# Four recurrent and mixture layers on one core: gate products of the prologue and the order of the last three chunks rearranged

## Chip, core and metric

The kernel runs on one core of one Trainium2 chip. The metric is device time in microseconds of one execution. Five engines appear: TensorE (PE, with its weight loads as PEld), VectorE (DVE), ScalarE (ACT), GpSimd (POOL) and SyncE (SP), which issues most DMA transfers.

## What is computed

Input x is 32 sequences of 128 time steps with 128 features; cond has 128 features per sequence. Four layers follow each other, each added to its input:

```python
# L0: GRU with a per-sequence term from cond
vz, vr, vh = video @ C_z + b_z, video @ C_r + b_r, video @ C + b
z = sigmoid(x_t @ W_z + h @ U_z + vz)
r = sigmoid(x_t @ W_r + h @ U_r + vr)
h = (1 - z) * h + z * tanh(x_t @ W + r * h @ U + vh)
# L1: shared expert + top 2 of 8 experts, gates from sigmoid(x @ router_w.T + t_bias)
out = (shared(x) + sum_e gate_e * (gelu(x @ rw1_e.T) @ rw2_e.T)) / 3
# L2: adapter of rank 8, made per sequence from cond (layernorm, W1, gelu, W2)
mid = gelu(x @ base_down + (x @ a2) @ b2.T)
out = mid @ base_up.T + (mid @ b1) @ a1.T
# L3: plain RNN
h = tanh(x_t @ Wx + b + h @ Wh)
```

## The kernel before

Features lie on the 128 partitions, and time is cut into 16 chunks of 8 steps (256 columns, `CB`, 32 per step). The layers are pipelined over chunks: in iteration c the GRU (L0) works on chunk c step by step, the experts (L1) on chunk c-1 and in part c-2, the adapter (L2) on c-2, and the RNN (L3) on chunk c-3, one RNN step per GRU step. Every engine has one instruction stream whose order is written out by hand; semaphores join them. `slot_a` and `slot_b` say what each engine does in the two gaps of a GRU step. Iterations 0 to 4 are written out, 5 to 14 are a hardware loop, 15 is written out (`run_iterations`). None of these is touched, save a part of iteration 0.

**Prologue.** SP issues in order: the first part of `gru` (cond, the cond weights `G_C`, biases), `xin[0]`, the rest of `gru` (`G_W:G_END`: gate weights W and recurrent weights U) in one transfer with the semaphore `s_gru`, `xin[1]`, the RNN start, `ada`, four parts of `w2`, `moe` (L225 to L233). ACT loads `cond` and `const`. TensorE zeroes five PSUM banks with products of a zero tile `filler` (L341), then makes the three cond products (L347) with filler products between them (`keep_warm`, L334: 512 columns that add zero to a bank), and transposes the layernorm output (L356). DVE runs a layernorm on cond (L986 to L994; its power is POOL's L284), then adds the biases to the cond products (vterm, L1000), then makes `gate_lo` (L1003), the low half of the gate weights, from `gate_hi` (ACT, L830). ACT prefills the gate banks with vterm (L817, L822). POOL makes `x_lo` (L274) and `u_scaled` (L288, L289, semaphore `u_ready`). Float32 products with x are split in two f32r halves: a "high" product with both halves of the weights (L367) and a "low" one (L374). L663 to L669 add W x of chunk 0 into the banks of r, h and z: nine f32r matmuls; each GRU step then adds U h with float32 matmuls (L680, L682, L687), which the profile shows as two each. The first step's `setup` runs `router_terms` (L362) and the adapter's hidden product (L441) in its gaps.

**End.** After iteration 15, L693 to L802 (TensorE), L943 to L973 (ACT) and L1239 to L1279 (DVE) are written out. They finish chunk 15 of the experts (products `up_high`, `up_low`, `moe_down`, `shared_down`), chunks 14 and 15 of the adapter and chunks 13 to 15 of the RNN. `step(chunk, k)` is one RNN step (L594), followed by its tanh on ACT (L905). `gate_steps` is the chain of 14 small DVE operations that makes the top 2 gates (L1062 to L1105), at whose end the gates are turned (L1047) and go through DRAM to `gates_wide`, which `gate_hidden` multiplies into `hid` (L1118). For chunk 15 a part of the gates is widened by ACT (`widen`, L930) and turned by TensorE (`gates_by_row`, L516). Chunk 15 of the adapter is worked in two groups of 16 sequences (`low_rank_group`, `whole_group`, `add_group`, `gelu_mid_group`). `rnn_input` (L598) opens an RNN chunk.

Of the kernel before, what the change touches and what calls it, by code (L numbers as in the profile page):

```python
# [32 lines left out]
def recurrent_stack_kernel(nc, x_t, gru_pack, cond_nat, moe_pack, ada_pack, w2_pack, const_pack, out_t):  # L33
# [4 lines left out]
    with ctx:  # L38
# [6 lines left out]
        def sem(name):  # L45
            return ctx.enter_context(nc.semaphore(name))
# [59 lines left out]
        s_cond_w, s_gru, s_cond, s_moe, s_ada, s_const, s_h30 = (  # L106
            sem(n) for n in ("cond_weights_loaded", "gru_loaded", "cond_loaded", "moe_loaded",
# [48 lines left out]
        def cols(s, n=1):  # L156
            return slice(s * B, (s + n) * B)
# [31 lines left out]
        WARM = {0: ((0, 3), (2, 4), (1, 2), (1, 2), (1, 2), (0, 2), (0, 2), (1, 3)),  # L189
# [34 lines left out]
        def _(sp):  # L224
            sp.dma_start(gru[:, 0:G_W], gru_pack[:, 0:G_W]).then_inc(s_cond_w, 16)  # L225
            sp.dma_start(xin[0][:, :], x_t[:, 0:CB]).then_inc(x_loaded[0], 16)
            sp.dma_start(gru[:, G_W:G_END], gru_pack[:, G_W:G_END]).then_inc(s_gru, 16)
# [42 lines left out]
        def _(pool):  # L270
# [16 lines left out]
            pool.wait_ge(s_gru, 16)  # L287
# [38 lines left out]
        def _(pe):  # L326
# [19 lines left out]
            for n in range(3):  # L346
                last = mm(ps_b[:, n * B:(n + 1) * B], gru[:, G_C + n * 128:G_C + (n + 1) * 128],  # L347
                          gru[:, G_COND:G_COND + B], start=(n == 0), stop=True, skip_group_check=True)
                if n < 2:
                    keep_warm(1)  # L350
            last.then_inc(v_mm, 1)
            keep_warm(1)
# [4 lines left out]
            keep_warm(2)  # L357
# [74 lines left out]
            def setup(c, s, slot):  # L432
# [3 lines left out]
                if (c, s, slot) == (0, 0, 0):  # L436
                    router_terms()
                if (c, s, slot) == (0, 0, 1):

                    pe.wait_ge(c_ready, 1)  # L440
                    mm(ps_c[:, 0:B], ada[:, A_W1:A_W1 + D], adah[:, 0, :], start=True, stop=True).then_inc(h2_mm, 1)  # L441
# [224 lines left out]
            project_z(-1, 1)  # L666
            project_low_r(-1, 1)
            project_low_h(1)
            project_low_z(1)  # L669

            def iteration(h, p):
                c = 2 * h + p
                for s in range(ST):
                    before = hist[p][:, cols(s - 1)] if s else hist[1 - p][:, cols(ST - 1)]
                    if has(c, 0):
                        if isinstance(c, int) and c * ST + s == 0:
                            pe.wait_ge(h_zero, 1)
                            pe.wait_ge(u_ready, 2)
                        need(pe, h_ready, c * ST + s)
                        mm(ps_rh[p][:, cols(s)], gate_u(0), before, start=False, stop=True,  # L680
                           skip_group_check=True).then_inc(r_mm, 1)
                        mm(ps_z[p][:, cols(s)], gate_u(1), before, start=False, stop=True,  # L682
                           skip_group_check=True).then_inc(z_mm, 1)
                    slot_a(h, p, c, s)
                    if has(c, 0):
                        pe.wait_ge(rh_ready, c * ST + s + 1)
                        mm(ps_rh[p][:, CB + s * B:CB + (s + 1) * B], gate_u(2), rh[:, :], start=False, stop=True,  # L687
                           skip_group_check=True).then_inc(c_mm, 1)
# [26 lines left out]
            up_low(UP_BANKS[0], 1, 5).then_inc(rw1_mm, 1)  # L715
            pe.wait_ge(logit_ready, c)
            up_high(ps_c, 0, 0)
            pe.wait_ge(hid_ready, 2 * c - 2)
            moe_down(2)
            moe_down(3).then_inc(moe_mm, 1)  # L720
            pe.wait_ge(n_prefilled, LAST)
            step(LAST - 2, 1)
# [4 lines left out]
            u_and_down(c, slice(0, CB))  # L727
            step(LAST - 2, 3)
            up_high(UP_BANKS[1], 0, 6)
            up_high(UP_BANKS[1], 1, 7)  # L730
            add_low_rank(c, um_ready, 1, pre_mm)
# [4 lines left out]
            up_high(ps_b, 0, 2)  # L736
            up_high(ps_b, 1, 3)
            v_and_up(c)
            up_low(ps_b, 0, 2)
            up_low(ps_b, 1, 3).then_inc(sw3_mm, 1)  # L740
            step(LAST - 2, 5)
            pe.wait_ge(wide_ready, 1)
            gates_by_row()
            add_low_rank(c, vm_ready, 0, ada_mm)
            step(LAST - 2, 6)
# [3 lines left out]
            step(LAST - 2, 7)  # L749
# [12 lines left out]
            step(LAST - 1, 2)  # L762
# [18 lines left out]
            step(LAST - 1, 3)  # L781
            add_group(0, DOWN_BANKS, 1, um_group, pre_group)
            whole_group(1, DOWN_BANKS, A_DOWN, x1)
            add_group(1, DOWN_BANKS, 1, um_group, pre_group)
            step(LAST - 1, 4)
            step(LAST - 1, 5)
# [3 lines left out]
            step(LAST - 1, 6)  # L790
            add_group(0, ADD_BANKS, 0, vm_group, ada_group)
            whole_group(1, ADD_BANKS, A_UP, mid)
            add_group(1, ADD_BANKS, 0, vm_group, ada_group)
# [11 lines left out]
        def _(act):  # L805
# [147 lines left out]
            step(LAST - 2, 3)  # L953
            act.wait_ge(gates_ready, c)
            widen().then_inc(wide_ready, 1)
            gelu_mid(c)
            step(LAST - 2, 4)
            gelu_hidden(c, 1)
            step(LAST - 2, 5)
            step(LAST - 2, 6)  # L960
            step(LAST - 2, 7)
# [3 lines left out]
            for k in range(1, 6):  # L965
                step(LAST - 1, k)
            gelu_mid_group(0)
            gelu_mid_group(1)
            step(LAST - 1, 6)
            step(LAST - 1, 7)  # L970
# [5 lines left out]
        def _(dve):  # L976
# [4 lines left out]
            def ln(ins):  # L981
# [10 lines left out]
            assert ln_count[0] == LN_VAR  # L992
            dve.wait_ge(ln_pow, 1)
# [5 lines left out]
            dve.wait_ge(v_mm, 1)  # L999
            v.tensor_tensor(vterm[:, :, :], ps_b[:, 0:3 * B].rearrange("p (n b) -> p n b", b=B),  # L1000
                            gru[:, G_B:G_B + 3].unsqueeze(2).broadcast_to([128, 3, B]), ALU.add).then_inc(v_ready, 1)
# [240 lines left out]
            gate_hidden(c, 0)  # L1242
            gate_hidden(c, 1)
            gate_steps(c, range(0, 8))
            make_x1(slice(0, CB), 0, ps_a, moe_mm, c - 1, x1_ready)
            gate_steps(c, range(8, GATE_STEPS))
# [83 lines left out]
```

## Time and profile before

| what | us |
|---|---|
| median of 3 runs | 321.57 (317.4 to 321.79) |
| the profiled execution | 317.01 |
| its span, first to last instruction | 315.0 |
| TensorE busy in it | 308.4 (98%) |
| VectorE, ScalarE, GpSimd busy | 216.3, 163.2, 25.8 |

The profile is one execution. Times in its rows are microseconds from the start of the span unless marked ns; a timeline row gives start, duration, engine, line, operation, out<-in, count, and in brackets the idle time of the engine before it with what ended it. A chain row gives start and the time that the piece adds to the chain that ended last. Matmuls overlap, so starts and the chain's shares say more than their durations.

### The profile page before, as it was taken

The page shows a single profiled execution, that of the slowest core. Times are in us where ns is not written, and L with a number is a line of the kernel's source. Part 1 is how long each engine was busy: PE and PEld are TensorE (multiplying, and loading weights), DVE is VectorE, ACT ScalarE, POOL GpSimd, SP SyncE. Part 2 cuts the span into 40 slices and gives each one's busy share as a digit, 9 for nine tenths or more (in the row PEclk, how much of TensorE's full clock was granted, in tenths as well). Part 3 has the DMA queues.
Part 4 walks back from the last instruction along what each step waited for, and adds up shares of the span by engine and source line. Part 5 has one row for each costly group of instructions (what it writes and reads, how often), then busy time and mean ns, then how long its engine had stood idle before and what let it go on. Part 6 is the DMA issues. An engine that isn't in the chain of part 4 may idle for free.

```text
span 315.0 us, 7599 instructions
## 1 busy us (share of the span) xinstructions
PE 308.4 (98%) x2369; PEld 286.3 (91%) x2369; DVE 216.3 (69%) x954; ACT 163.2 (52%) x680; POOL 25.8 (8%) x43
## 2 busy tenths in 40 slices
PE   8999999999999999999999999999999999999986
PEld 4788988999999999999999999999999999998973
DVE  4347777777777777777767777777777777777520
ACT  4434354465646465665556465655656564554322
POOL 4000000000010100001010101000010101000110
PEclk9999999999999999999999999999999999999999
DMA  7800020202011030303020120303030200102101
GB/s 229 334 2 19 4 83 2 85 3 84 3 49 57 4 100 3 101 0 102 0 75 27 29 73 2 100 2 100 0 101 1 72 30 27 60 5 83 53 19 33
DMA packets 17299, 17.00 MB, mean 54 GB/s; under 512 B 4064, under 2 KB 16256, under 8 KB 17280
## 3 DMA queue, kind: packets, MB, share of 16 engines
q1 hardware_dynamic: 17088, 16.64, 16.8%
q8 instruction: 10, 0.16, 0.2%
q10 hardware_dynamic: 192, 0.12, 0.1%
q14 instruction: 9, 0.07, 0.1%
HBM read 14.40 MB, written 2.36 MB: 53 GB/s over the span
## 4 chain that ended last, share of the span: by engine, by line
PE 93%; DMA 3%; DVE 2%; ACT 1%; issue 1%; SPq 0%; POOL 0%; DVEq 0%
PE ps_a L523 9%; PE ps_z L682 9%; PE ps_n L594 8%; PE ps_rh L680 7%; PE ps_rh L687 7%; PE ps_c L367 6%; PE ps_b L367 6%; PE ps_a L528 5%; PE ps_a L466 5%; PE ps_a L485 4%; PE ps_rh L367 3%; PE ps_b L374 3%; PE ps_n L598 2%; PE ps_n L334 2%; PE ps_c L374 2%; PE ps_a L460 2%
## 5 line engine op out<-in xcount | busy, mean ns | idle before, releaser
L912 ACT ACTIVATE rgate<-ps_rh 128x32 f32<-128x32 f32 x128 | 25.3, 198 | 65.5 <-PE ps_rh L680 65.4
L918 ACT ACTIVATE cand<-ps_rh 128x32 f32<-128x32 f32 x128 | 25.3, 198 | 49.4 <-PE ps_rh L687 48.9
L682 PE MATMUL ps_z<-hist,u_scaled 128*128 128x32 f32 x256 | 49.6, 276 | 0.0
L1220 DVE SCALAR_TENSOR_TENSOR rh<-rgate,hist 128x32 f32<-128x32 f32 x128 | 25.0, 195 | 33.8 <-ACT rgate L912 30.1
L594 PE MATMUL ps_n<-rnn,ada 128*128 128x32 f32 x256 | 47.5, 268 | 0.6 <-ACT rnn L905 0.6
L680 PEld LDWEIGHTS ps_rh<-hist,u_scaled 128*128 128x128 f32 x256 | 41.6, 190 | 6.9 <-DVE hist L1233 4.3
L594 PEld LDWEIGHTS ps_n<-rnn,ada 128*128 128x128 f32 x256 | 40.3, 191 | 4.4 <-ACT rnn L905 3.3
L1229 DVE SCALAR_TENSOR_TENSOR take<-zgate,cand 128x32 f32<-128x32 f32 x128 | 24.1, 189 | 28.8 <-ACT cand L918 28.7
L687 PE MATMUL ps_rh<-rh,u_scaled 128*128 128x32 f32 x256 | 42.3, 247 | 0.0
L680 PE MATMUL ps_rh<-hist,u_scaled 128*128 128x32 f32 x256 | 41.5, 244 | 0.2 <-DVE hist L1233 0.2
L687 PEld LDWEIGHTS ps_rh<-rh,u_scaled 128*128 128x128 f32 x256 | 38.3, 188 | 3.2 <-DVE rh L1220 3.0
L682 PEld LDWEIGHTS ps_z<-hist,u_scaled 128*128 128x128 f32 x256 | 38.9, 192 | 0.0
L905 ACT ACTIVATE rnn<-ps_n 128x32 f32<-128x32 f32 x128 | 25.3, 198 | 23.9 <-PE ps_n L594 21.6
L523 PE MATMUL ps_a<-hid,moe 128*128 128x256 f32 x120 | 35.5, 400 | 0.4 <-DVE hid L1118 0.4
L298 POOL TENSOR_TENSOR x_lo<-xin,x_hi 128x256 fp32r<-128x256 f32 x15 | 10.9, 729 | 222.6 <-DVE hist L1233 222.6
L1233 DVE SCALAR_TENSOR_TENSOR hist<-keep,take 128x32 f32<-128x32 f32 x128 | 24.5, 192 | 4.4
L1224 DVE SCALAR_TENSOR_TENSOR keep<-zgate,hist 128x32 f32<-128x32 f32 x128 | 24.6, 192 | 3.7
L914 ACT ACTIVATE zgate<-ps_z 128x32 f32<-128x32 f32 x128 | 25.3, 198 | 3.3
L528 PE MATMUL ps_a<-shared,moe 128*128 128x128 f32 (+1 forms) x88 | 22.5, 339 | 0.3 <-DVE adapt L1029 0.3
L367 PE MATMUL ps_c<-x_hi,up_hi 128*128 128x256 f32 x62 | 22.4, 362 | 0.0
L1118 DVE TENSOR_TENSOR hid<-hid,gates_wide 128x512 f32<-128x512 f32 x31 | 21.4, 689 | 1.0 <-DMA gates_wide<-gate_rows_scratch 1.0
L523 PEld LDWEIGHTS ps_a<-hid,moe 128*128 128x128 f32 x120 | 19.4, 191 | 1.3 <-DVE hid L1118 0.5
(172 smaller groups left out, 657.5 us busy)
## 6 DMA issues: line engine op xcount, KB each, us to landing
gates_wide<-gate_rows_scratch SPq DMA_DIRECT2D x62, 128.0 KB, 3.0
xin<-x_t_dram SPq DMA_DIRECT2D x16, 128.0 KB, 2.4
w<-w_pack_dram SPq DMA_DIRECT2D x4, 512.0 KB, 7.3
out_dram<-yout SPq DMA_DIRECT2D x15, 128.0 KB, 2.5
moe<-moe_pack_dram SPq DMA_DIRECT2D x1, 908.0 KB, 10.0
gru<-gru_pack_dram SPq DMA_DIRECT2D x1, 384.0 KB, 4.4
ada<-ada_pack_dram SPq DMA_DIRECT2D x1, 337.5 KB, 4.4
gru<-gru_pack_dram SPq DMA_DIRECT2D x1, 262.0 KB, 3.0
```

The source lines that it names most:

```text
L367: mm(out, w, s_hi, start=first, stop=False, skip_group_check=True)
L523: return mm(bank[:, 0:CB], moe[:, M_RW2 + k * 128:M_RW2 + (k + 1) * 128], hid[:, k], start=first, stop=(k == 3), skip_group_check=True)
L528: return mm(bank[:, part], moe[:, M_SW2 + k * 128:M_SW2 + (k + 1) * 128], shared[:, k, part], start=(k == 0), stop=False, skip_group_check ...
L594: mm(out[:, cols(k)], ada[:, A_WH:A_WH + D], before, start=False, stop=True, skip_group_check=True).then_inc(n_mm, 1)
L680: mm(ps_rh[p][:, cols(s)], gate_u(0), before, start=False, stop=True, skip_group_check=True).then_inc(r_mm, 1)
L682: mm(ps_z[p][:, cols(s)], gate_u(1), before, start=False, stop=True, skip_group_check=True).then_inc(z_mm, 1)
L687: mm(ps_rh[p][:, CB + s * B:CB + (s + 1) * B], gate_u(2), rh[:, :], start=False, stop=True, skip_group_check=True).then_inc(c_mm, 1)
L905: fn(rnn[q][:, cols(k)], src[:, cols(k)], ACT.Tanh).then_inc(n_ready, 1)
L912: fn(rgate[:, :], ps_rh[p][:, cols(s)], ACT.Tanh, scale=0.5).then_inc(r_ready, 1)
L914: fn(zgate[:, :], ps_z[p][:, cols(s)], ACT.Tanh, scale=0.5).then_inc(z_ready, 1)
L918: fn(cand[:, :], ps_rh[p][:, CB + s * B:CB + (s + 1) * B], ACT.Tanh).then_inc(cand_ready, 1)
L1220: v.scalar_tensor_tensor(rh[:, :], rgate[:, :], 1.0, before, ALU.add, ALU.mult).then_inc(rh_ready, 1)
```

## The change

In the prologue the second transfer of `gru` becomes two (gate weights with `s_gru`, recurrent weights with `s_gru_u`); the fillers between the cond products go behind them (one less behind the transpose, one less in the first step); the z products of chunk 0 move behind the first r product of the recurrence, and `router_terms` into the second gap of the first step; vterm moves ahead of the layernorm's last operation. In the end RNN steps change places with expert and adapter products, both halves of the second `gelu_hidden` and `gelu_mid` change places, `gelu_mid_group` moves up between RNN steps, and the gate chain of chunk 15 is cut at 6 instead of 8 with the second `gate_hidden` behind the first part and `make_x1` behind the whole.

```diff
         def _(sp):
...
-            sp.dma_start(gru[:, G_W:G_END], gru_pack[:, G_W:G_END]).then_inc(s_gru, 16)
+            sp.dma_start(gru[:, G_W:G_U], gru_pack[:, G_W:G_U]).then_inc(s_gru, 16)
+            sp.dma_start(gru[:, G_U:G_END], gru_pack[:, G_U:G_END]).then_inc(s_gru_u, 16)
...
-            pool.wait_ge(s_gru, 16)
+            pool.wait_ge(s_gru_u, 16)
...
-        WARM = {0: ((0, 3), (2, 4), ...
+        WARM = {0: ((0, 2), (2, 4), ...
...
-                if n < 2:
-                    keep_warm(1)
             last.then_inc(v_mm, 1)
-            keep_warm(1)
+            keep_warm(3)
...
             nc.tensor.transpose(ps_c[:, 0:B], lnbuf[:, 2, :], ident[0:B, 0:B]).then_inc(ln_tp, 1)
-            keep_warm(2)
+            keep_warm(1)
...
-                if (c, s, slot) == (0, 0, 0):
+                if (c, s, slot) == (0, 0, 1):
                     router_terms()
-                if (c, s, slot) == (0, 0, 1):
                     pe.wait_ge(c_ready, 1)
...
             project_h(1)
-            project_z(-1, 1)
             project_low_r(-1, 1)
             project_low_h(1)
-            project_low_z(1)
...
-                            pe.wait_ge(u_ready, 2)
+                            pe.wait_ge(u_ready, 1)
                         mm(ps_rh[p][:, cols(s)], gate_u(0), before, ...).then_inc(r_mm, 1)
+                        if isinstance(c, int) and c * ST + s == 0:
+                            project_z(-1, 1)
+                            project_low_z(1)
                         mm(ps_z[p][:, cols(s)], gate_u(1), before, ...).then_inc(z_mm, 1)
                     slot_a(h, p, c, s)
+                            pe.wait_ge(u_ready, 2)
```

TensorE's end, where only the order changes (LAST is 15):

```diff
+            pe.wait_ge(n_prefilled, LAST)
+            step(LAST - 2, 1)
             pe.wait_ge(logit_ready, c)
             up_high(ps_c, 0, 0)
-            pe.wait_ge(hid_ready, 2 * c - 2)
-            moe_down(2)
-            moe_down(3).then_inc(moe_mm, 1)
-            pe.wait_ge(n_prefilled, LAST)
-            step(LAST - 2, 1)
             up_high(ps_c, 1, 1)
             up_low(ps_c, 0, 0)
             up_low(ps_c, 1, 1).then_inc(sw1_mm, 1)
             step(LAST - 2, 2)
-            u_and_down(c, slice(0, CB))
-            step(LAST - 2, 3)
+            pe.wait_ge(hid_ready, 2 * c - 2)
+            moe_down(2)
+            moe_down(3).then_inc(moe_mm, 1)
             up_high(UP_BANKS[1], 0, 6)
             up_high(UP_BANKS[1], 1, 7)
-            add_low_rank(c, um_ready, 1, pre_mm)
+            step(LAST - 2, 3)
+            u_and_down(c, slice(0, CB))
             up_low(UP_BANKS[1], 0, 6)
             up_low(UP_BANKS[1], 1, 7).then_inc(rw1_mm, 1)
             step(LAST - 2, 4)
             pe.wait_ge(gelu_ready, 2 * c - 2)
             up_high(ps_b, 0, 2)
+            add_low_rank(c, um_ready, 1, pre_mm)
             up_high(ps_b, 1, 3)
-            v_and_up(c)
             up_low(ps_b, 0, 2)
             up_low(ps_b, 1, 3).then_inc(sw3_mm, 1)
             step(LAST - 2, 5)
+            v_and_up(c)
             gates_by_row()
+            step(LAST - 2, 6)
             add_low_rank(c, vm_ready, 0, ada_mm)
-            step(LAST - 2, 6)
+            step(LAST - 2, 7)
             shared_down(0, LAST_MOE)
             shared_down(1, LAST_MOE)
-            step(LAST - 2, 7)
...
             step(LAST - 1, 1)
-            step(LAST - 1, 2)
             low_rank_group(0, A2, x1, x1_group, u_mm_group)
             low_rank_group(1, A2, x1, x1_group, u_mm_group)
             whole_group(0, DOWN_BANKS, A_DOWN, x1)
-            step(LAST - 1, 3)
+            step(LAST - 1, 2)
             add_group(0, DOWN_BANKS, 1, um_group, pre_group)
             whole_group(1, DOWN_BANKS, A_DOWN, x1)
+            step(LAST - 1, 3)
             add_group(1, DOWN_BANKS, 1, um_group, pre_group)
             step(LAST - 1, 4)
-            step(LAST - 1, 5)
             low_rank_group(0, B1, mid, mid_group, v_mm_group)
             low_rank_group(1, B1, mid, mid_group, v_mm_group)
             whole_group(0, ADD_BANKS, A_UP, mid)
-            step(LAST - 1, 6)
+            step(LAST - 1, 5)
             add_group(0, ADD_BANKS, 0, vm_group, ada_group)
             whole_group(1, ADD_BANKS, A_UP, mid)
+            step(LAST - 1, 6)
             add_group(1, ADD_BANKS, 0, vm_group, ada_group)
             step(LAST - 1, 7)
```

ACT and DVE:

```diff
             step(LAST - 2, 2)
-            step(LAST - 2, 3)
             act.wait_ge(gates_ready, c)
             widen().then_inc(wide_ready, 1)
+            step(LAST - 2, 3)
+            gelu_hidden(c, 1)
+            step(LAST - 2, 4)
             gelu_mid(c)
-            step(LAST - 2, 4)
-            gelu_hidden(c, 1)
...
-            for k in range(1, 6):
+            step(LAST - 1, 1)
+            step(LAST - 1, 2)
+            gelu_mid_group(0)
+            step(LAST - 1, 3)
+            gelu_mid_group(1)
+            for k in range(4, 8):
                 step(LAST - 1, k)
-            gelu_mid_group(0)
-            gelu_mid_group(1)
-            step(LAST - 1, 6)
-            step(LAST - 1, 7)
...
+            dve.wait_ge(v_mm, 1)
+            v.tensor_tensor(vterm[:, :, :], ...).then_inc(v_ready, 1)
             dve.wait_ge(ln_pow, 1)
             ln(v.tensor_scalar(lnbuf[:, 2, :], lnbuf[:, 0, :], lnstat[:, 4:5], None, ALU.mult))
-            dve.wait_ge(v_mm, 1)
-            v.tensor_tensor(vterm[:, :, :], ...).then_inc(v_ready, 1)
...
             gate_hidden(c, 0)
+            gate_steps(c, range(0, 6))
             gate_hidden(c, 1)
-            gate_steps(c, range(0, 8))
+            gate_steps(c, range(6, GATE_STEPS))
             make_x1(slice(0, CB), 0, ps_a, moe_mm, c - 1, x1_ready)
-            gate_steps(c, range(8, GATE_STEPS))
```

## Rows read from the trace of the kernel before

**Rows 1.** Page, 40 slices of 7.9 us: granted TensorE clock, DMA busy share (tenths).

```profile
PEclk9999999999999999999999999999999999999999
DMA  7800020202011030303020120303030200102101
```

**Rows 2.** Page: the chain that ended last, by engine.

```profile
PE 93%; DMA 3%; DVE 2%; ACT 1%; issue 1%; SPq 0%; POOL 0%; DVEq 0%
```

**Rows 3.** DMA issues up to 26 us: KB each, us from issue to landing.

```profile
gru<-gru_pack_dram SPq DMA_DIRECT2D x1, 384.0 KB, 4.4
```

**Rows 4.** Timeline of the prologue, all engines.

```profile
3.82 0.27 DVE L988 TENSOR_SCALAR lnbuf<-cond,lnstat 32x128 f32<-32x128 f32 x1
4.05 0.47 PE L347 MATMUL ps_b<-gru 128*128 128x32 f32 x2
...
4.40 0.42 ACT L813 ACTIVATE x_hi<-xin 128x256 fp32r<-128x256 f32 x1 [1.25 <-DMA xin<-x_t_dram]
...
5.51 0.71 POOL L274 TENSOR_TENSOR x_lo<-xin,x_hi 128x256 fp32r<-128x256 f32 x1
...
5.65 0.66 DVE L994 TENSOR_SCALAR lnbuf<-lnbuf,lnstat 32x128 f32<-32x128 f32 x1 [0.75 <-POOL lnstat L284]
...
6.09 0.52 ACT L830 ACTIVATE gate_hi<-gru 128x384 fp32r<-128x384 f32 x1 [1.27 <-DMA gru<-gru_pack_dram]
6.20 0.85 POOL L288 TENSOR_SCALAR u_scaled<-gru 128x256 f32<-128x256 f32 x1
6.34 0.26 DVE L1000 TENSOR_TENSOR vterm<-ps_b,gru 128x96 f32<-128x96 f32 x1
...
6.65 0.56 DVE L1003 TENSOR_TENSOR gate_lo<-gru,gate_hi 128x384 fp32r<-128x384 f32 x1
...
7.38 0.36 PE L367 MATMUL ps_rh<-x_hi,gate_hi 128*128 128x256 f32 x1 [0.23 <-ACT ps_rh L817]
...
8.53 0.30 PE L680 MATMUL ps_rh<-hist,u_scaled 128*128 128x32 f32 x2
...
9.35 0.41 PE L687 MATMUL ps_rh<-rh,u_scaled 128*128 128x32 f32 x2
...
10.49 0.41 PE L680 MATMUL ps_rh<-hist,u_scaled 128*128 128x32 f32 x2
```

**Rows 5.** Chain that ended last, 4 to 12 us: start, share, piece.

```profile
9.06 0.43 PE ps_b L362 x4
...
9.76 0.65 PE ps_n L334 x3
```

**Rows 6.** Timeline of TensorE in the last chunks: the idle times.

```profile
300.82 0.41 PE L594 MATMUL ps_n<-rnn,ada 128*128 128x32 f32 x2 [0.29 <-ACT rnn L905]
...
304.16 0.49 PE L766 MATMUL ps_b<-mid,adapt 128*128 128x128 f32 x2 [0.45 <-ACT mid L940]
...
306.51 0.67 PE L598 MATMUL ps_n<-x,ada 128*128 128x256 f32 x2 [0.38 <-ACT rnn L905]
```

**Rows 7.** Chain that ended last, from 280 us: start, share, piece.

```profile
289.06 0.24 PE ps_rh L374 x2
...
297.79 0.14 PE ps_n L594 x2
297.93 0.94 PE ps_rh L523 x4
...
302.12 0.30 PE ps_a L775 x2
```

**Rows 8.** Timeline of DVE and ACT in the last chunks.

```profile
288.24 0.69 DVE L1118 TENSOR_TENSOR hid<-hid,gates_wide 128x512 f32<-128x512 f32 x1 [0.37 <-DMA gates_wide<-gate_rows_scratch]
...
290.24 0.17 DVE L1081 SCALAR_TENSOR_TENSOR gmask<-sel 128x16 f32<-128x16 f32 x1
...
290.73 0.42 DVE L1155 SCALAR_TENSOR_TENSOR x<-ps_a,x 128x256 f32<-128x256 f32 x1
...
289.33 0.60 ACT L854 ACTIVATE hid<-ps_rh 128x512 f32<-128x512 f32 x1 [1.23 <-PE ps_rh L374]
```

More of the change, by code:

```diff
@@ L103, in recurrent_stack_kernel @@
         ps_a, ps_b, ps_c = bank("ps_a"), bank("ps_b"), bank("ps_c")
-        s_cond_w, s_gru, s_cond, s_moe, s_ada, s_const, s_h30 = (
-            sem(n) for n in ("cond_weights_loaded", "gru_loaded", "cond_loaded", "moe_loaded",
+        s_cond_w, s_gru, s_gru_u, s_cond, s_moe, s_ada, s_const, s_h30 = (
+            sem(n) for n in ("cond_weights_loaded", "gate_weights_loaded", "u_weights_loaded", "cond_loaded", "moe_loaded",
                              "ada_loaded", "const_loaded", "rnn_start_loaded"))
@@ L185, in recurrent_stack_kernel @@
         LOW_UP = ((0, 6, 0), (0, 6, 1), (0, 7, 0), (1, 0, 1))
-        WARM = {0: ((0, 3), (2, 4), (1, 2), (1, 2), (1, 2), (0, 2), (0, 2), (1, 3)),
+        WARM = {0: ((0, 2), (2, 4), (1, 2), (1, 2), (1, 2), (0, 2), (0, 2), (1, 3)),
                 1: ((0, 3), (0, 2), (1, 2), (0, 1), (0, 1), (0, 2), (0, 0), (0, 0))}
@@ L685, in iteration @@
                     if has(c, 0):
+                        if isinstance(c, int) and c * ST + s == 0:
+                            pe.wait_ge(u_ready, 2)
                         pe.wait_ge(rh_ready, c * ST + s + 1)
@@ L952, in _ @@
             step(LAST - 2, 2)
-            step(LAST - 2, 3)
             act.wait_ge(gates_ready, c)
             widen().then_inc(wide_ready, 1)
+            step(LAST - 2, 3)
+            gelu_hidden(c, 1)
+            step(LAST - 2, 4)
             gelu_mid(c)
-            step(LAST - 2, 4)
-            gelu_hidden(c, 1)
-            step(LAST - 2, 5)
-            step(LAST - 2, 6)
-            step(LAST - 2, 7)
+            for k in range(5, 8):
+                step(LAST - 2, k)
             step(LAST - 1, 0)
@@ L992, in _ @@
             assert ln_count[0] == LN_VAR
+            dve.wait_ge(v_mm, 1)
+            v.tensor_tensor(vterm[:, :, :], ps_b[:, 0:3 * B].rearrange("p (n b) -> p n b", b=B),
+                            gru[:, G_B:G_B + 3].unsqueeze(2).broadcast_to([128, 3, B]), ALU.add).then_inc(v_ready, 1)
             dve.wait_ge(ln_pow, 1)
@@ L995, in _ @@
             assert ln_count[0] == LN_OUT
-            dve.wait_ge(v_mm, 1)
-            v.tensor_tensor(vterm[:, :, :], ps_b[:, 0:3 * B].rearrange("p (n b) -> p n b", b=B),
-                            gru[:, G_B:G_B + 3].unsqueeze(2).broadcast_to([128, 3, B]), ALU.add).then_inc(v_ready, 1)
             dve.wait_ge(gate_hi_ready, 1)
```

## The prediction

> **What bounds the kernel now.** I read the page first: the granted TensorE clock reads 9 tenths or more in every slice [rows 1], and the chain that ended last is 93% TensorE [rows 2]. So in the middle (15 chunks of some 17.4 us) the time is TensorE's stream of work, and the change leaves that stream alone. It can only move the two ends: the first 10 us, where TensorE waits for inputs, and the last 29 us, where it waits inside short dependency chains. Of the span of 315.0 us everything between 10.5 and 286 us should shift rigidly. The profiled execution took 317.01 us, 2.0 more than its span; the median shown is 321.57, 4.6 above it, and one run shown is at 317.4. I take differences from the profiled execution and put them on the median, since the edits have nothing to do with what separates the runs.
>
> **The prologue, product by product.** What starts the gate products at 7.38 us [rows 4]? Two things end almost together. First, the weights: their one transfer of 384 KB was issued at 1.66 and took 4.4 us [rows 3]; ACT's gate_hi starts at 6.09 on it (0.52), DVE's gate_lo 6.65 (0.56), ending 7.21, and TensorE starts 0.14 to 0.17 behind. Second, the vterm chain: L994 ends at 6.31, vterm 6.34 to 6.60, the prefill of ps_rh 6.63 to 7.23.
>
> - *Two transfers.* xin's transfer, next ahead in the same queue, lets x_hi start at 4.40; the 384 KB then need until about 6.05, so they flow in 1.65 us. Half of them lands at about 4.40 + 0.83 = 5.2, so gate_hi runs 5.3 to 5.8, 0.8 us earlier. The other half (U) should land where the whole did, 6.05, or up to 0.2 later if rows half as long cost more. SP issues every later transfer 0.45 us later; the transfers behind are queued on data, not on issue, so I cost that at 0; if it shows it is at most 0.45 us on the adapter's input (DVE idles 0.3 us for it before, with nothing urgent behind), which the recurrence doesn't wait for.
> - *Products back to back, vterm ahead of L994.* The three L347 products began at 4.05 (two matmuls each, 0.47 with both [rows 4]) and ended at 5.91, with a filler matmul behind each of the first two; without those, six matmuls at some 0.22 us end at about 5.4. vterm then needs neither L994 nor POOL's pow: 5.45 to 5.71. The prefill of ps_rh follows gate_hi on ACT: 5.84 to 6.44, no longer late.
> - *What is late next: L994 itself.* It is now ahead of gate_lo with vterm behind it gone. It took 0.66 us for 32x128, while POOL's L274 ran 5.51 to 6.22; the same form, L988, took 0.27 at 3.82 [rows 4]. I read it as held until POOL was done. Held again, it ends at 6.31, and gate_lo runs 6.35 to 6.91. If it isn't held, gate_lo ends at 6.58. I take 6.91: it is what the row shows. TensorE starts at 7.08 instead of 7.38: 0.3 gained (0.6 at best).
> - *Three z products behind the first r product.* Before the first r product six f32r matmuls stand instead of nine; each takes 0.12 (L374, 0.24 for two) [rows 7]. 8.53 becomes 7.08 + 0.03 + 6 x 0.12 + 0.1 = 7.9. u_ready 1 comes from POOL's L288 at 7.05, u_ready 2 at 7.6, both in time. The z product ends at about 8.87 and zgate follows, before cand needs it. The c product comes 0.82 behind the r product as before: 8.73 for 9.35 [rows 4].
> - *What gives part of it back.* router_terms (0.43 for four matmuls) moves behind the c product; there one filler (0.65/3 = 0.22) goes [rows 5]. Before, that slot ended just when hist was ready, 10.49; now it is 0.22 longer: 8.73 + 0.24 + 2 x 0.22 + 0.43 + 0.22 = 10.06 to 10.1, against hist at 9.85. So the second step's r product starts at 10.1 for 10.49: **the prologue gains 0.4 us**, bounds 0 and 0.7. From there the steps run at 2.07 us a piece whoever fills them. The expert weights and w2 had landed before their use (the moved bytes drop to nothing behind the second slice, 15.8 us [rows 1], and the first expert weight is used at 17.4), so nothing there holds the earlier start.
>
> Here a rule speaks against the change. The row first: gate_lo (two SBUF inputs) ran 6.65 to 7.21 across POOL's L288 and L289 and took 0.56, between a 128x256 and a 128x512 of DVE (0.42 and 0.69 in [rows 8]), so it wasn't held. The Trainium skill (SBUF — State Buffer, "Who interferes with whom") says that a DVE instruction with two SBUF inputs and a GpSimd one that reads SBUF exclude each other for a whole instruction. L994's row agrees with an exclusion of this kind, gate_lo's doesn't. What it would make of this case is the second rival.
>
> **The end.** TensorE's idle times there that the new order touches [rows 6]: 0.29 twice where two RNN steps stand back to back (each then 0.41 instead of 0.14), 0.45 for gelu of mid, 0.38 before the last rnn_input. I walked through the new order with each piece's share of the stream from the chain [rows 7]: step 0.14, f32 128x256 product 0.22 per matmul, f32r 0.12, shared or expert down pair 0.94, group product 0.22, or 0.30 behind a step.
>
> - *First part, 288.7 to step 7 of the last chunk but two.* All work stays, only the order differs. Step 1 now stands right behind up_low (end 289.30), whose gelu (0.60, [rows 8]) ACT takes first: its tanh starts at about 289.83, step 2 can't start before 290.07, and an isolated step costs 0.41: 0.2 lost. On DVE the first six gate operations (the sixth, L1081, starts 290.24, 1.39 behind the first [rows 8]) push the second gate_hidden from 288.24 to 289.29, ending 289.98; the two expert products need it at about 290.2: hidden, with 0.2 to spare; without that cover it costs one for one. x1 is made after all gate operations: about 291.85 instead of 291.15. TensorE comes to it at 291.86 behind U1's four products and step 3: 0.07 lost. mid's gelu and the two masks end before their products are due (0 to 0.1 each). What goes: the exposed waits for x1, v_and_up and the mask, together some 0.4. Sum: step 7 and the shared products end at 297.72 for 297.93: 0.2 gained, bounds -0.3 and 0.6. The last gates leave 0.8 us earlier (turned at 291.15), so the last transfer and gated rows are early too.
> - *Last chunk but one.* expert down ends 300.18. Step 2 no longer fills the wait for x1's group: x1 starts at 300.22 (before 300.43), group 0 is done at 300.51, so TensorE idles about 0.4 before the low-rank product (end 301.02). In exchange steps 2, 3 and 4 stand between products: 301.60, 302.26, 302.94 (0.2 idle before the last, for tanh). gelu of group 0 is done at 302.2 and of group 1 at 302.8, before B1 needs them: the 0.45 goes. Then 303.24, 303.46, 303.68, step 5 303.82, 304.12, 304.34, step 6 304.48, 304.73, step 7 305.18, its tanh, rnn_input 305.54 for 306.51: **the end gains 1.0 us**, of which 0.8 here, bounds 0.3 and 1.6.
>
> Sum: 0.4 + 1.0 = 1.4 us. The profiled execution would take 315.6; the median 321.57 - 1.4 = 320.2.
>
> **Rivals.** *A: nothing is gained.* The bits of DVE and ACT that now come later (gate_hidden, x1, step 2's tanh) eat the first part, and router_terms eats the prologue: 0 to 0.5 gained, 321.3. For it: nearly all reserves are 0.1 to 0.2 us. Against: the two pairs of steps and the gelu wait are plain in the rows. *B: gate_lo held.* If DVE's gate_lo at 6.35 waits for POOL's L288 (started 6.20, ends 7.05), it ends 7.61, the products start at 7.78, the first r product at 8.6 and the second step at 10.75, 0.25 later than now; with the end's 1.0 the sum is 0.75 gained: 320.8. This is the rule above at work. Against it stands gate_lo's own 0.56 before. *C: slower.* Early on TensorE runs at its lower level although the clock row reads full: a pair of 128x32 f32 matmuls took 0.47 at 4.05 and 0.30 at 8.53 [rows 4], starts 0.21 and 0.11 apart, the two levels of 1.2 and 2.4 GHz. Two fillers go and the others move. If the rise of the clock comes after the gate products instead of before them, the 2.5 us of products, steps and fillers from 7.1 to 10.1 take twice as long: 2.3 us lost against 1.4 gained, 0.9 slower: 322.5. It decides from about 1.4 us of TensorE time at the lower level behind 7.1 us. Against it: TensorE has no idle stretch over 0.1 us before 6 us with the change either. *D: more is gained*, L994 not held and the first part free of stalls: 2.3 us, 319.3.
>
> **How the numbers follow.** Forecast 0.6, A 0.14, B 0.08, C 0.06, D 0.12. All lie within 2% of 321.57 (6.4 us), which is about what a measurement of this kernel can tell from no change. What could show more is the spread of the runs: if most runs of the changed kernel fall where the profiled one did (317.0), the time reads 315.6, 1.9% below the median, and 315.0 with D's gain. So faster 0.06, same 0.93, slower 0.01. The range takes the sum at both places of the runs: 314.9 (profiled level, 2.1 gained) to 321.6 (no gain at the median).
>
> **What would show it.** Right: gate_hi at about 5.3 us; vterm before L994; gate_lo ending near 6.9; first r product near 7.9, second near 10.1; the tail's steps 2 and 5 without 0.29 of idle each, no wait on mid's gelu, the last rnn_input 19.7 us behind the router products (285.8 in the trace) instead of 20.7. Wrong: a TensorE wait on hid or x1 over 0.3 us near 290 to 292, gate_lo over 1 us, fillers 0.43 apart behind 7 us, or a middle (10.5 to 286) that doesn't shift rigidly.

## The result, and the profile after

Over 20 runs each, the changed kernel takes 316.25 us in the median and the kernel before 317.43; the ratio is 0.9971 with a 95% interval of 0.9959 to 0.9983, some 0.9 us faster (0.5 to 1.3) and far within 2%. The median of 321.57 from which I had started came of three runs, two of which (321.57, 321.79) lay in a group that holds 3 of the 20 runs of before and isn't in that ratio. By this ratio the sum of 1.4 us was half again too large. The same kernel was timed twice more, against the kernel before each time (e1, e13): 1.7 us (0.8 to 2.7) and 2.0 us (1.0 to 3.0). So the times alone don't settle 0.9 against 1.4; the traces below do that, part by part. The 320.2 that I made of the sum lies above both medians, 2.8 us above that of the kernel before.

The profiled execution of the changed kernel took 317.05 us, as long as that of before (317.01), though most of its runs lie at 315.6 to 316.4. So this one trace shows no gain, and shows why one doesn't suffice. The timeline of its prologue, all engines:

```profile
4.05 1.33 PE L348 MATMUL ps_b<-gru 128*128 128x32 f32 x6
...
5.03 0.52 ACT L831 ACTIVATE gate_hi<-gru 128x384 fp32r<-128x384 f32 x1 [0.50 <-DMA gru<-gru_pack_dram]
5.19 0.85 PE L335 MATMUL ps_n<-filler 128*128 128x512 bf16 x3
5.39 0.71 POOL L275 TENSOR_TENSOR x_lo<-xin,x_hi 128x256 fp32r<-128x256 f32 x1
5.49 0.26 DVE L995 TENSOR_TENSOR vterm<-ps_b,gru 128x96 f32<-128x96 f32 x1 [0.73 <-PE ps_b L348]
5.67 0.52 DVE L998 TENSOR_SCALAR lnbuf<-lnbuf,lnstat 32x128 f32<-32x128 f32 x1
...
6.20 0.85 POOL L289 TENSOR_SCALAR u_scaled<-gru 128x256 f32<-128x256 f32 x1
6.22 0.79 DVE L1004 TENSOR_TENSOR gate_lo<-gru,gate_hi 128x384 fp32r<-128x384 f32 x1
...
7.06 0.38 PE L366 MATMUL ps_rh<-x_hi,gate_hi 128*128 128x256 f32 x1 [0.26 <-DVE gate_lo L1004]
...
7.88 0.31 PE L676 MATMUL ps_rh<-hist,u_scaled 128*128 128x32 f32 x2
...
8.94 0.31 DVE L1009 TENSOR_SCALAR adah<-ps_c,ada 128x32 f32<-128x32 f32 x1 [1.93 <-DMA ada<-ada_pack_dram]
9.17 0.18 DVE L1221 SCALAR_TENSOR_TENSOR rh<-rgate,hist 128x32 f32<-128x32 f32 x1
...
9.50 0.38 PE L688 MATMUL ps_rh<-rh,u_scaled 128*128 128x32 f32 x2 [0.73 <-DVE rh L1221]
...
10.73 0.39 PE L676 MATMUL ps_rh<-hist,u_scaled 128*128 128x32 f32 x2
```

Up to the first r product, at 7.88, it goes as forecast (8.53 in [rows 4]). Then DVE stands 1.93 us before adah, which waits for the transfer of ada, and rh is queued behind it: the c product comes at 9.50 and the second r product at 10.73, later than the 10.49 of before. The chain of this window says it in one row, start and share:

```profile
3.55 5.30 DMA ada<-ada_pack_dram
```

The chain of the end, where the answers to [rows 7] are and the four group products that wait:

```profile
288.31 1.13 PE ps_a L521 x4
...
290.60 0.26 PE ps_n L592 x2
...
292.41 0.62 PE ps_a L464 x4
...
294.16 0.53 PE ps_a L483 x4
...
295.31 0.57 PE ps_a L464 x4
...
296.90 0.65 PE ps_a L483 x4
...
300.07 0.96 PE ps_rh L521 x4
301.06 0.30 DVE x L1258
301.40 0.49 PE ps_b L766 x2
...
306.53 0.67 PE ps_n L596 x2
```

From the first gated expert product (288.31) to the last rnn_input (306.53) there are 18.22 us, against 287.93 to 306.51, 18.58, before: the end gains 0.36 us and not 1.0. Between 10.7 and 286 us nothing changed: from the second r product to the router products it is 275.32 us before and 275.26 here.

### The profile page after: what moved, and what is told of

The parts are those of the page before. It is cut to its first block, busy times and chain, and to the rows that moved or that the text cites. A ratio compares the mean times of both kernels' runs of the same rounds, so it can differ in the third digit from the quotient of the medians.

```text
span 315.0 us, 7597 instructions
## 1 busy us (share of the span) xinstructions
PE 308.1 (98%) x2367; PEld 286.1 (91%) x2367; DVE 216.3 (69%) x954; ACT 163.4 (52%) x680; POOL 25.7 (8%) x43
## 4 chain that ended last, share of the span: by engine, by line
PE 92%; DMA 4%; DVE 1%; SPq 1%; issue 0%; ACT 0%; DVEq 0%
PE ps_a L521 9%; PE ps_z L681 9%; PE ps_n L592 8%; PE ps_rh L676 7%; PE ps_rh L688 7%; PE ps_c L366 6%; PE ps_b L366 6%; PE ps_a L526 5%; PE ps_a L464 5%; PE ps_a L483 4%; PE ps_b L373 3%; PE ps_rh L366 3%; PE ps_n L596 2%; PE ps_n L335 2%; PE ps_c L373 2%; PE ps_a L458 2%
```

## The experiments

**e1: the changed kernel again.** No edit.

> The changed kernel once more, nothing edited. The profiled execution of it took 317.05 us, while most of its runs lie at 315.6 to 316.4. Theory T (the transfer of ada lands late in some executions: 8.85 us there against 7.5 before, and adah, in front of rh on DVE, holds the first GRU step): if this profile comes from a run at about 316, ada lands by 8.0, adah waits under 0.5 us and the second r product starts at 10.0 to 10.2; if from one at about 317, ada lands near 8.9 and it starts at 10.7. Rival R (the spread has nothing to do with the prologue): the second r product starts at 10.7 in either. Ratio to the kernel before 0.996 to 0.998.

Median 316.16 (12 runs), ratio 0.9946 (0.9916 to 0.9975). Its profiled execution, 316.45 us, has ada landing near 8.4, adah at 8.47 and the second r product at 10.26: 0.47 us earlier than in the first trace, of a difference of 0.60. That is the direction of theory T, though T had ada landing by 8.0 in such a run; one pair of traces shows no more. The end is the same to the hundredth: 18.22 us.

**e2: the prologue alone.** All edits up to the first GRU step, none in the end.

> Only the prologue's edits on the kernel before. By my forecast: 0.4 us faster than before (ratio 0.9987). By theory T: 0.4 faster when ada lands in time and 0.2 slower when it doesn't (10.7 for 10.49 in the trace), so a ratio between 0.9987 and 1.0006.

Median 316.97, ratio 0.9981 (0.9963 to 0.9999), 0.6 us. In the trace adah starts at 8.16, and the second r product at 10.06, which is the 10.06 to 10.1 of the forecast.

**e3: the end alone.**

> Only the end's edits on the kernel before. By my forecast: 1.0 us faster (ratio 0.9968). By what the trace of the changed kernel shows (router products to the last rnn_input 20.54 us for 20.70, with 0.2 of it a gates transfer that landed later than before): 0.2 to 0.4 us faster, ratio 0.9987 to 0.9994, and rnn_input 20.3 to 20.6 us behind the router products.

Ratio 0.9972 (0.9952 to 0.9992); the interval takes in both expectations. The trace tells them apart: 18.22 us again from the gated product on, and 20.16 from the router products (no wait for the gates' transfer here). More telling is what this trace shows of the old prologue: gate_hi starts at 6.71 and the products at 7.88, half a us later than in the trace on which I had forecast (7.38).

**e4: adah behind the first keep**, in the changed kernel.

```diff
-            dve.wait_ge(s_ada, 16)
-            v.tensor_scalar(adah[:, 0, :], ps_c[:, 0:B], ...)
 ...
             def setup(c, s, slot):
+                if (c, s, slot) == (0, 0, 0):
+                    dve.wait_ge(s_ada, 16)
+                    v.tensor_scalar(adah[:, 0, :], ps_c[:, 0:B], ...)
```

> The changed kernel with adah (the operation that waits for the ada transfer) moved on DVE from before the first rh to behind the first keep. Theory T: the first c product starts 0.82 behind the r product, near 8.7 instead of 9.50; the hidden product, which needs adah, then ends near 10.1, and the second r product starts at 10.0 to 10.2 whatever ada does: 0.5 us less than a run in which ada is late, 0 less than one in which it isn't; ratio to the kernel before 0.995 to 0.996, and a narrower spread of runs. Rival R: nothing changes, ratio as of the changed kernel.

Median 316.21 (8 runs), ratio 0.9963 (0.9922 to 1.0003): as the changed kernel, no narrower. So ada's lateness is rare or small in most runs, and doesn't alone make the group of runs near 317.2. The trace, of an execution of 317.24 us, shows what else does. TensorE's timeline:

```profile
5.19 1.47 PE L335 MATMUL ps_n<-filler 128*128 128x512 bf16 x3
...
7.11 0.58 PE L366 MATMUL ps_rh<-x_hi,gate_hi 128*128 128x256 f32 x1
7.49 0.41 PE L366 MATMUL ps_rh<-x_hi,gate_lo 128*128 128x256 f32 x1
...
8.55 0.47 PE L676 MATMUL ps_rh<-hist,u_scaled 128*128 128x32 f32 x2
...
11.28 0.39 PE L676 MATMUL ps_rh<-hist,u_scaled 128*128 128x32 f32 x2
```

Three fillers take 1.47 us here and 0.85 in the first trace, and the gate products start 0.21 apart instead of 0.12: the clock is at its lower level (1.2 GHz) until about 10 us. The second r product comes at 11.28, 1.2 later than the 10.06 in the traces of e2 and e7. This was rival C, for one execution. The traces of e13 (the changed kernel, 317.15 us) and e15 (316.99) show the same: three fillers in 1.47 us, second r product at 11.38 and 11.27; and the kernel before has it too (e5). Idle time isn't the cause here: in e4, e13 and e15 TensorE was busy for 4.00 of 4.00 us from 3 to 7 and for 3.00 of 3.00 from 7 to 10. Why the clock rises only near 10 us in these executions stays open.

**e5: the last chunk alone**, on the kernel before: steps 2 to 7 of chunk 14 and the two gelus of mid's groups.

> On the kernel before, only the order of the last chunk but one (steps 2 to 7 and the two gelus of mid's groups). From the first gated expert product of the end to the last rnn_input there were 18.58 us before and 18.22 in the changed kernel. Theory S (this part gains 0.6 us and the part ahead of it loses 0.25): 17.95 to 18.05, and 0.6 us faster than before (ratio 0.998). My forecast's own split (0.8 here, 0.2 ahead): 17.8. Rival (both parts gain): 18.3 to 18.4, as half of the 0.36.

**e6: the end's first part alone**, on the kernel before.

> On the kernel before, only the order of the end's first part (steps 1 to 7 of chunk 13, gelu_hidden before gelu_mid, gate chain cut at 6 and make_x1 behind it). Theory S: 18.80 to 18.90 us from the first gated expert product to the last rnn_input, against 18.58 before, and 0.1 to 0.3 us slower than before (ratio 1.0005). My forecast: 18.4, 0.2 faster (0.9994). Rival (both parts gain): 18.3 to 18.4.

The times say nothing (0.9994, 0.996 to 1.0027, and 0.9987, 0.9958 to 1.0017); the profiled executions took 318.3 (with gate products 0.21 apart, from 8.01 us on) and 322.05. The traces do, since the end doesn't depend on where it starts. TensorE's timeline of e5:

```profile
289.66 1.13 PE L523 MATMUL ps_a<-hid,moe 128*128 128x256 f32 x4 [0.46 <-DVE hid L1119]
...
301.17 1.11 PE L523 MATMUL ps_rh<-hid,moe 128*128 128x256 f32 x4
...
307.80 0.67 PE L598 MATMUL ps_n<-x,ada 128*128 128x256 f32 x2 [0.38 <-ACT rnn L905]
```

and of e6:

```profile
292.73 1.13 PE L523 MATMUL ps_a<-hid,moe 128*128 128x256 f32 x4 [0.45 <-DVE hid L1117]
...
304.32 1.11 PE L523 MATMUL ps_rh<-hid,moe 128*128 128x256 f32 x4
...
311.55 0.67 PE L598 MATMUL ps_n<-x,ada 128*128 128x256 f32 x2 [0.38 <-ACT rnn L905]
```

The last two rows of each fence bound the last chunk: 6.63 us in e5 and 7.23 in e6, which is also the 7.23 of before (299.28 to 306.51). The new order is worth 0.60 there. The first two bound the first part: 11.59 in e6, 11.51 in e5, 11.35 in the trace of before. In the new order this part is 0.24 longer than that. Theory S holds, with one addition that e12 brings.

e6's trace also shows what an execution of 322 us is. Windows of it (stretch, busy time of each engine, granted clock, DMA share, GB/s):

```profile
core 0: us, PE busy (x) PEld busy (x) DVE busy (x) ACT busy (x) POOL busy (x), PEclk, DMA share, GB/s
4.00:7.90 3.90, 2.09 (x13) 1.14 (x11) 2.20 (x7) 1.57 (x4) 2.35 (x4) 0.95 0.98 313
7.90:12.00 4.10, 4.09 (x20) 4.09 (x21) 0.70 (x3) 0.56 (x3) 0.35 (x1) 0.50 1.01 399
12.00:16.00 4.00, 4.00 (x16) 2.72 (x17) 0.89 (x6) 1.04 (x6) 0.00 (x0) 0.50 0.60 249
16.00:20.00 4.00, 4.00 (x24) 3.12 (x23) 1.11 (x6) 1.51 (x7) 0.00 (x0) 0.78 0.00 0
```

and its TensorE timeline ahead of that:

```profile
4.93 0.38 PE L334 MATMUL ps_n<-filler 128*128 128x512 bf16 x1
6.30 0.24 PE L356 MATMUL ps_c<-const,lnbuf 32*128 32x32 f32 x1 [0.99 <-DVE lnbuf L993]
6.48 0.61 PE L334 MATMUL ps_n<-filler 128*128 128x512 bf16 x2
7.91 0.58 PE L367 MATMUL ps_rh<-x_hi,gate_hi 128*128 128x256 f32 x1 [0.83 <-DVE gate_lo L1002]
```

Here the clock had risen already by 4 us (a filler takes 0.38 instead of 0.61), the short work was done early, and TensorE idled 0.99 us for the layernorm output and 0.83 for gate_lo. Then the clock stands at 0.50 (1.2 GHz) from 7.9 to beyond 16 us, and the first two GRU steps take 3.5 and 3.7 us instead of 2.07 (r products at 10.00, 13.53 and 17.19). The Trainium skill (TensorE: Matmul & The Clock Gate, "What's actually happening") has the half clock as the default and activity as what releases it. The fall behind the idle time agrees with that; the 8 us at half with TensorE busy throughout don't follow from it, and e14 shows 68 us of the kind.

**e7: the changed kernel with the end's first part in the old order.**

> The changed kernel with the end's first part in the old order (PE, ACT and DVE), prologue and last chunk as changed. Theory S: 18.0 us from the first gated expert product to the last rnn_input, and 0.25 us faster than the changed kernel: lowest runs near 315.4, ratio to before 0.995 to 0.996. Rival (both parts gain): slower than the changed kernel by 0.2.

17.98 us from the gated product on (287.17 to 305.15), as expected, but a median of 316.23 against 316.25 and 316.16: the 0.24 us can't be seen in the times.

**e8: gate weights and U in one transfer again**, in the changed kernel.

```diff
-            sp.dma_start(gru[:, G_W:G_U], gru_pack[:, G_W:G_U]).then_inc(s_gru, 16)
-            sp.dma_start(gru[:, G_U:G_END], gru_pack[:, G_U:G_END]).then_inc(s_gru_u, 16)
+            sp.dma_start(gru[:, G_W:G_END], gru_pack[:, G_W:G_END]).then_inc(s_gru, 16)
```

> The changed kernel with the gate weights and U again in one transfer. By my forecast gate_hi then starts near 6.1, gate_lo near 6.65 and the products at 7.35: 0.3 us later than with two, first r product 8.1, second r product 10.3 to 10.4. Theory T2 (the split delays ada, which then holds rh; in four traces with two transfers ada took 5.3, 4.8, 4.5 us and in one with one transfer 4.4): ada lands by 7.6 and adah isn't waited for by rh, so that the two effects nearly cancel, ratio within 0.0005 of the changed kernel. If the split is worth what I forecast, the ratio is 0.001 above it.

Median 316.98, ratio 0.998 (0.9947 to 1.0012): 0.7 us above the changed kernel's medians, but the interval holds the changed kernel's 0.9971 too, so the times don't show it. gate_hi starts at 6.49, the products at 7.73 and the second r product at 10.69, while adah, at 7.81, is waited for by nobody. T2's half (one transfer, ada early) is true. Against the traces with two transfers and ada in time (10.06 in e2 and e7) one transfer costs 0.63, more than my 0.3; against the first trace, with ada late (10.73), the two do cancel.

**e9: more fillers in the kernel before.** After e6 there was a new theory, K: idle time of TensorE ahead of the gate products makes the clock fall, and that makes the runs near 322 us.

```diff
             last.then_inc(v_mm, 1)
-            keep_warm(1)
+            keep_warm(4)
 ...
-            keep_warm(2)
+            keep_warm(4)
```

> The kernel before with three more fillers behind the cond products and two more behind the transpose, so that TensorE isn't idle while it waits for the layernorm output and the gate weights. Theory K (the runs of the kernel before near 321.6 us are those in which the granted clock, already at full, falls in that idle time and stays at half for the first GRU steps, as one trace shows: 0.50 from 7.9 to 16 us): none of the 12 runs lies at 320.5 to 322.5 (before: 17 of 86), the others at 317.0 to 318.5, 0 to 0.3 us slower where the fillers delay the transpose. Rival (those runs have another cause): 2 or 3 of 12 at 321 to 322.

Median 316.95, 316.3 to 318.19, no run at 320 or more: five matmuls that compute nothing, and the median is 0.8 us under the 317.78 of the kernel before on the same chip; the ratio is 0.9974 (0.9942 to 1.0006). Of all 150 runs of the kernel before, 28 lie at 320.9 to 322.5; at that rate none in 12 would come up by chance once in twelve times, so e9 alone is weak. Of 44 runs of the changed kernel none lies there, and that can hardly be chance. (Beyond 340 lie two of those 150 and three of those 44, too few to compare; e10 and e14 each caught one in the trace.)

**e10: the changed kernel without its fillers** in front of the gate products (keep_warm(3) and keep_warm(1) taken out).

> The changed kernel without its three fillers behind the cond products and the one behind the transpose: TensorE idles from about 5.3 to 6.2 and 6.4 to 7.0 us. Theory K: runs 4 to 4.5 us above the lowest come back (2 to 4 of 12 at 319.5 to 321.5), or the clock rises later in most runs (317.0 to 317.5 instead of 316.0); the lowest runs stay at 315.6 to 316.2. Rival (the fillers are worth nothing): the distribution of the changed kernel, 315.6 to 317.4 with no run at 319.5 to 321.5.

Median 319.69 (13 runs), ratio 1.0031 (0.9998 to 1.0064): six runs at 319.3 to 319.8, three at 346 to 348, and only two near 317. With four matmuls less than the changed kernel it is 3.4 us slower. So the fillers are worth their time in either kernel. K's own picture is met in part: I had expected the lowest runs to stay at 315.6 to 316.2, and the lowest is 316.98; and for the six runs at 319.3 to 319.8 there is no trace, so that the clock makes them isn't shown. Nor does every idle time bring a fall: TensorE stood 0.80 us ahead of the gate products in e3 and 0.82 in e8, and the products behind it are 0.12 apart. The profiled execution was one of 348.13 us: in it TensorE idles 0.86 and 0.76 us before 7.30, the gate products start 0.21 apart from then on, and at 24 to 29 us fillers still take 0.61 each and 1.04 for two; equal products are at half speed up to about 83 us. Its clock row reads 9 throughout.

**e11: GpSimd idle while DVE works**, in the changed kernel.

```diff
+            pool.wait_ge(gate_lo_ready, 1)
             low_x_first()
             pool.wait_ge(s_gru_u, 16)
```

> The changed kernel with x_lo and u_scaled on GpSimd waiting for gate_lo, so that GpSimd does nothing while DVE does the layernorm's last operation and gate_lo. If GpSimd holds DVE: the layernorm's last operation takes 0.27 us (0.52 to 0.74 in five traces), gate_lo 0.56 (0.56 to 0.79), gate_lo ends near 6.55 instead of 6.90 to 7.05 and the first product starts near 6.7. If it doesn't: 0.5 to 0.7 as before. In either case the first r product then waits for u_scaled and starts at 8.1 to 8.3 (7.8 to 7.9 in the changed kernel), so the whole is 0.2 us slower (ratio to before 0.9975).

The DVE timeline of this trace:

```profile
5.30 0.27 DVE L999 TENSOR_SCALAR lnbuf<-lnbuf,lnstat 32x128 f32<-32x128 f32 x1 [0.25 <-POOL lnstat L285]
...
6.47 0.56 DVE L1005 TENSOR_TENSOR gate_lo<-gru,gate_hi 128x384 fp32r<-128x384 f32 x1 [0.90 <-ACT gate_hi L832]
```

0.27 us for the layernorm's last operation, as against 0.52, 0.74, 0.67, 0.57 and 0.70 in the traces with x_lo beside it (after, e1, e2, e4, e7), and 0.27 again in e12 and e15, where x_lo waits too: GpSimd held it. The median is 317.88, 1.6 us above the changed kernel, where I had expected 0.2. The traced execution (320.5 us) idles 0.89 us before the gate products and has the clock at 0.50 from 8 to 16 us, as in e6. But u_scaled is late as well, and the first r product starts at 8.80 for 7.9; how much of the 1.6 us is the clock in the other runs isn't shown.

**e12: all that helped, together**: e7, x_lo on GpSimd behind gate_lo, adah as in e4, and u_scaled on ACT:

```diff
             prefill_z(0)
+            act.wait_ge(s_gru_u, 16)
+            fn(u_scaled[:, 0:2 * D], gru[:, G_U:G_U + 2 * D], ACT.Copy, scale=0.5).then_inc(u_ready, 1)
+            fn(u_scaled[:, 2 * D:3 * D], gru[:, G_U + 2 * D:G_END], ACT.Copy, scale=0.25).then_inc(u_ready, 1)
```

> Prologue and last chunk as changed, the end's first part in the old order, x_lo on GpSimd behind gate_lo, u_scaled on ACT behind the prefills, adah behind the first keep. By the theories on hold and ada: products from 6.7, first r product 7.6, second 9.9 to 10.0; 18.0 us from the first gated expert product to the last rnn_input; lowest runs near 315.3, ratio to before 0.9945 to 0.9955, 0.3 to 0.4 us faster than the changed kernel. If the hold isn't there: as the kernel without the first part, 315.6 to 316.4.

Median 316.02, ratio 0.9953 (0.9929 to 0.9976). Products from 6.84, but low products wait for x_lo, first r product 8.00, second 10.14: no better than e2 and e7. In the end it took 18.23 us, not 18.0, with the old order. Its DVE timeline says why:

```profile
286.43 0.69 DVE L1120 TENSOR_TENSOR hid<-hid,gates_wide 128x512 f32<-128x512 f32 x1
287.73 0.69 DVE L1120 TENSOR_TENSOR hid<-hid,gates_wide 128x512 f32<-128x512 f32 x1 [0.62 <-DMA gates_wide<-gate_rows_scratch]
```

The old order wants the second half of the gates at once and waits for its transfer, 0.62 us here, 0.37 in [rows 8], and the first part follows that wait. In the eight traces with the old order it took 11.19 us (e9, no wait), 11.31, 11.35, 11.36, 11.41, 11.51, 11.51 and 11.61 (e12), 11.41 in the mean. The new order puts six gate operations in that wait and took 11.59 to 11.61 in all nine traces that have it: steadier, and 0.19 longer in the mean.

**e13, e14, e15: changed, without the first part, combined, on one chip.**

> The changed kernel, for comparison on one chip with the next two: most runs at 315.7 to 316.4, 18.22 us from the first gated expert product to the last rnn_input.

> The same as e7, the end's first part in the old order. If the 0.24 us that the traces show is real time: the lower group of runs lies 0.1 to 0.25 us under that of e13. If the new order's later second gated product hides late transfers of the gates that the old order has to wait for: within 0.1 us of e13.

> The same as e12. If holding DVE less, ACT's u_scaled and adah behind keep are worth what e12's trace suggests (second r product 10.14): 0.1 us slower to 0.1 us faster than e14 and 0.1 to 0.3 under e13.

Medians 316.23, 316.25 and 316.25, the lower groups of runs at 315.8, 315.7 and 315.7 and up; ratios 0.9937 (0.9904 to 0.997), 0.9969 (0.9953 to 0.9986), 0.9954 (0.9927 to 0.9981). No difference among them: the end's first part is a draw in the times, and the combination beats the kernel before but not the changed one.

The profiled execution of e14 took 346.27 us, and its trace shows how. It has the changed prologue, and ada landed after 9.6, against 8.85 in the first trace. DVE's row, TensorE's two, and the clock row of the page (40 slices of 8.6 us):

```profile
9.71 0.31 DVE L1010 TENSOR_SCALAR adah<-ps_c,ada 128x32 f32<-128x32 f32 x1 [2.85 <-DMA ada<-ada_pack_dram]
...
10.26 0.38 PE L688 MATMUL ps_rh<-rh,u_scaled 128*128 128x32 f32 x2 [1.58 <-DVE rh L1222]
...
11.90 0.61 PE L676 MATMUL ps_rh<-hist,u_scaled 128*128 128x32 f32 x2
...
PEclk9655555558999999999999999999999999999999
```

rh stood behind adah, TensorE idled 1.58 us for rh, and then the clock went to 0.50 and stayed there from about 11 to 79 us, with TensorE busy throughout: 30 us. So a late ada can cost far more than the 0.7 us of the first trace. In the 32 runs of e4, e12 and e15, where adah isn't ahead of rh, none lies beyond 340 us; against three in 44 for the changed kernel that is too few to show that moving adah prevents it.

## Why the forecast was right and wrong

- **Where the sum was put** failed: "the edits have nothing to do with what separates the runs". What separates them is in the main how long TensorE's clock stays at half: up to about 10 us in the traces at 317 to 318.3 us of e4, e5, e13 and e15, to beyond 16 us in e6 and e11 (322.05 and 320.5), to about 80 us in e10 and e14 (348.13 and 346.27); in the first trace it is ada. And the prologue's edits act on that: 28 of 150 runs of the kernel before lie at 320.9 to 322.5 us, none of 44 of the changed kernel. Which edit does most (fillers in one piece, gate weights early) isn't separated. So 321.57 was no level to subtract from: 320.2 would have been slower than the 317.43 at which the kernel before really lies, and 316.25 was measured. The forecast named the other place, 315.6, but gave "faster" only 0.06. That the measured time lies in its range is owed to the range covering both places. The fillers that I had counted as 0.22 us of delay each help to hold the kernel near 316 (e10). As a difference, 1.4 was forecast and 0.9 measured (1.7 and 2.0 in e1 and e13); the traces give 0.36 for the end, and 0.43 for the prologue with ada in time.
- **Prologue, 0.4 us**: about right, partly by luck, as the terms were others. Two transfers bring gate_hi to 4.82 to 5.85 in eleven traces (mean 5.34); with one transfer it starts at 6.09 to 6.84 in six (mean 6.52). I forecast 0.8 earlier and it is 1.2; I had read the time of before off the earliest of these. What the forecast took as its bound, L994 held until GpSimd is done and gate_lo behind it (6.91), came out at 6.86 to 7.05 in the seven traces with two transfers, the fillers and GpSimd's work as changed.
- **"which the recurrence doesn't wait for"**, said of ada, failed. adah is ahead of rh in DVE's queue. It cost 0.7 us in the first trace, 0.2 in e1, 0 in e2 and e7, and in e14 an idle time of 1.58 us with the clock's fall behind it. That I named what is queued on SP and not what is queued on DVE is the mistake.
- **End, first part, 0.2 gained**: failed, it loses 0.24 against the trace of before, 0.19 against the mean of the old order's traces. Step 2 starts at 290.45, the forecast 290.07 and the 0.38 by which this trace runs later, and u_and_down is where it was forecast too. But x1 (0.07 lost in the forecast), the masks and mid's gelu ("0 to 0.1 each") stop four group products: 0.62, 0.53, 0.57 and 0.65 in the chain, 2.37 us, where the same four took 0.68, 0.53, 0.45 and 0.45 before, 2.11. The first two waited before as well; the last two had been free and now wait, 0.12 and 0.20 us more in the chain.
- **End, last chunk, 0.8**: mechanism right, size 0.6: 6.62 or 6.63 us in every trace with the new order, 7.23 or 7.24 in every one with the old.
- **Rival B** didn't come: gate_lo isn't held for a whole GpSimd operation. It is held for a part, though: it took 0.64 to 0.79 us in the six traces where GpSimd's L289 had started 0.02 to 0.21 us before it (after, e2, e4, e7, e10, e13), and 0.56 in e1, where L289 started later and took 1.04 instead of 0.85. The six end 0.80 to 0.85 us behind L289's start, as if their own 0.56 began some 0.25 us behind it; in the trace of before, where gate_lo started 0.45 behind, it took 0.56. The rule of the Trainium skill (SBUF — State Buffer, "Who interferes with whom") names the right pair of instructions; an exclusion for the whole instruction would have ended gate_lo near 7.6, and the traces have 7.0 (GpSimd's spans in a profile are rough). **Rival C** came for single executions of either kernel. Its price of 2.3 us was too high: with the clock rising near 10 us the second r product came 1.2 to 1.3 later (e4, e13). What I had against it (no idle stretch over 0.1 us) doesn't bear on these, since they have none; where TensorE does idle (0.99 and 0.83 us in e6) the clock fell after it had risen, and I didn't ask what that costs.

## What to carry to other kernels

Before a difference is put on a median, ask what makes the runs differ: here the time that TensorE's clock spent at half decided between 316, 317, 322 and, rarely, 346 us. The traces at 320.5, 322, 346 and 348 us have idle times of TensorE of 0.8 to 1.6 us in the first 11 us (though 0.8 us alone brought no fall in e3 and e8), so a filler matmul that "costs" 0.22 us can be worth one or more; those near 317 have none, and the cause there is open. A transfer's landing time from one trace is one draw (0.75 us apart in six); look at what is queued in front of the recurrence on every engine, and assume the late end. And where a hand-made order is tightened, work out each mask and gelu against the instruction that needs it: reserves of 0.1 us turn into waits, while an order that is slower on average may absorb a transfer's scatter.

## What the runs showed of the hardware

- The granted clock of the profile isn't complete: it reads 1.00 up to 4 us, where 512-column fillers start 0.43 us apart, 1.00 from 7 to 10 us in e4 and e13, where equal products start 0.21 apart instead of 0.12, and 1.00 for all of e10's trace, where fillers start 0.43 apart at 25 us as well; e6, e11 and e14 show the 0.50. The spacing of equal matmuls is the surer reading.
- Once the clock had fallen it stayed at half although TensorE was busy without a gap: 4.09 of 4.10 us and 4.00 of 4.00 in e6's windows, and 10.00 of 10.00 us at 0.50 in each stretch from 20 to 70 us in e14.
- A DVE operation of 0.27 us (e11, e12, e15) took 0.51 to 0.74 beside a GpSimd one of 0.71, and ended 0.1 us behind it.
- A transfer of 384 KB let its reader start at 6.09 to 6.84 us in six traces; of its two halves sent one after the other, the first did so at 4.82 to 5.85 in eleven.
